# Graph layers of a transformer decoder on eight cores: order of ScalarE's work, a first head in halves, folds and ternary parts at other places

### What does this kernel compute?

```python
x = _layernorm(x + linear_attention(x))             # stage A
x = _layernorm(x + gat(ctx_512, adj=x))             # stage B, two graph layers
x = _layernorm(x + silu(x @ w1q) * (x @ w3q) @ w2q) # stage C, weights ternary_quant(w)
x = _layernorm(x + causal_attention(x))             # stage D
x = _layernorm(x + latent_cross_attention(x, ctx))  # stage E
x = _layernorm(x + top2_of_8_experts(x))            # stage F

def gat_layer(x, adj, W, a_self, a_neigh, b):       # 8 heads, 256 nodes, twice
    feat = einsum('nf,hfo->hno', x, W)
    e = einsum('hno,ho->hn', feat, a_self)[:, :, None] + einsum('hno,ho->hn', feat, a_neigh)[:, None, :]
    e = leaky_relu(e, 0.2) + -1e10 * (1.0 - adj)[None, :, :]
    alpha = softmax(e, axis=-1)
    return elu(einsum('hnm,hmo->hno', alpha, feat) + b[:, None, :])   # heads side by side
```

### What does the change do?

ScalarE moves a turned head ahead of the step's exponential instead of behind it. Head 8, the first of layer two, has its two halves of edge sums in two banks, with slopes and extreme by halves. All units are divided by VectorE and GpSimd together (before: all but 9, 10 and 12). The ternary parts are made at other places. The fold product ("c", 2) moves from the causal turns to the end of stage B, so that each causal turn has one fold beside it instead of two; the second half of ("c", 1) goes from the last turn of layer two to behind `nodes_back(0)`. Counts of fillers change. In stage A the edge sums of heads 0 and 1 follow the output projection, and the mask is made tile by tile.

```diff
-        FOLDS = [("b", 0), ("b", 1), ("c", 0), ("c", 1), ("e", 0), ("e", 1), ("e", 2), ("e", 3), ("k", 0), ("k", 1),
-                 ("k", 2), ("c", 2), ("c", 3), ("k", 3)]
+        FOLDS = [("b", 0), ("b", 1), ("c", 0), ("c", 1), ("c", 2), ("e", 0), ("e", 1), ("e", 2), ("e", 3), ("k", 0), ("k", 1),
+                 ("k", 2), ("c", 3), ("k", 3)]
         FOLD_SIZE = {"b": 16, "c": 8, "e": 4, "k": 4}
         FOLD_ORDER = [(f, i) for f, (product, _) in enumerate(FOLDS) for i in range(FOLD_SIZE[product])]
-        FOLD_B, FOLD_Q, FOLD_O = 2, 13, 8
-        FOLD_BANKS = (5, 7, 5, 7, 5, 7, 7, 0, 7, 0, 5, 0, 0, 5)
-        FOLD_BESIDE = [0, 0, 4, 4, 4, 0, 3, 3, 6] + [4] * 4 + [0, 4, 4]
-        FOLD_BESIDE_D = 2
-
-
-        PART, BY_GPSIMD = 2 * HP // 3, (2, 3, 4, 7, 8)
-        TERNARY_BESIDE = {(0, 10): (0,), "nodes": (2,), "rows": (1,), (1, 1): (3,), (1, 3): (4,), (1, 10): (5,), "normalised": (6,)}
+        FOLD_B, FOLD_Q, FOLD_O = 2, 13, 9
+        FOLD_BANKS = (5, 7, 5, 7, 5, 7, 5, 7, 0, 7, 0, 5, 0, 5)
+        FOLD_BESIDE = [0, 0, 4, 4, 4, 0, 3, 3, 6] + [4] * 4 + [0, 4, 0]
+        FOLD_BESIDE_D = 1
+
+
+        PART, BY_GPSIMD = 2 * HP // 3, (1, 3, 4, 7, 8)
+        TERNARY_BESIDE = {(0, 10): (0,), "nodes": (1,), "rows": (3,), (1, 1): (4,), (1, 10): (2,), "normalised": (5,)}
...
-        DIVIDED_BY_BOTH = (*range(GH + 1), GH + 3, *range(GH + 5, UNITS))
+        DIVIDED_BY_BOTH = tuple(range(UNITS))
...
-        EDGE_BANKS = (0, 1, 6)
-
-
-        KEEP_BUSY_A = (10, 1, 8)
-        KEEP_BUSY = (6, 4, 5, 11)
+        EDGE_BANKS, HALF_BANK = (0, 1, 6), 3
+
+
+        KEEP_BUSY_A = (12, 1, 8)
+        KEEP_BUSY = (5, 4, 5, 11)
         KEEP_BUSY_E = (2,)
 
-        KEEP_BUSY_B = [3, 4] + [1] * 3 + [0, 1, 1] + [0, 2, 1, 1] + [1, 0, 1, 2]
-
-        KEEP_BUSY_SEAM = (2, 1, 3, 7)
+        KEEP_BUSY_B = [3, 4, 2, 2, 1, 0, 1, 1] + [0, 2, 1, 1] + [1, 0, 1, 0]
+
+        KEEP_BUSY_SEAM = (3, 4)
+        LAST_C = FOLD_ORDER.index((4, 0))
...
-                node_features(0)
                 pe.wait_ge(ld["ident"], 16)
                 for t in range(TT):
+                    node_features(0, (t,))
                     pe.wait_ge(a_tok_done, t + 1)
                     ps = claim(2 + t, (at_done, t + 1))
                     for c in range(DC):
                         last = transpose(ps[:, c * P:(c + 1) * P], a_tok[:, t, c * P:(c + 1) * P])
                     last.then_inc(at_ps, 1)
-                    edge_sums(t)
...
-                for n in range(2, GH):
+                for n in range(GH):
...
+                    if n == GH and s == 1:
+                        to = claim(HALF_BANK, (b_lr, n + 1))[:, s * S:(s + 1) * S]
                     pe.matmul(to, sel_r[:, h, :], trow[:, :], start=True, stop=False)
                     last = pe.matmul(to, trow[:, s * P:(s + 1) * P], sel_r[:, GH + h, :].unsqueeze(1).broadcast_to([TR, TT, P]),
                                      start=False, stop=True)
+                    if n == GH and s == 0:
+                        last.then_inc(b_half_z, 1)
...
-                        keep_busy(claim(2), KEEP_BUSY_SEAM[2])
+                        keep_busy(claim(2), KEEP_BUSY_SEAM[0])
                         edge_sums(first)
                         edge_sums(first + 1)
                         node_features(1)
@@ -593,21 +599,21 @@
                             gat_mix(2 * l)
                     if l == 0:
                         node_rows(1, 0)
-                        keep_busy(claim(5), KEEP_BUSY_SEAM[0])
                     else:
                         nodes_back(0)
-                        keep_busy(claim(3), KEEP_BUSY_SEAM[0])
+                        fold(LAST_C - 4, LAST_C)
                     gat_mix(2 * l + 1)
                     if l == 0:
                         fold(folds_before(GH), folds_before(GH + 1))
-                        keep_busy(claim(3), KEEP_BUSY_SEAM[1])
                         node_rows(1, 1)
                     else:
-                        keep_busy(claim(3), KEEP_BUSY_SEAM[3])
+                        keep_busy(claim(3), KEEP_BUSY_SEAM[1])
+                        fold(LAST_C, LAST_C + 4)
                         nodes_back(1)
                 weight_sums(1)
-                fold_piece(4)
+                fold(LAST_C + 4, LAST_C + 8)
                 fold_piece(5)
+                fold_piece(6)
...
                 node_rows(0)
-                node_features(0)
                 for t in range(TT):
                     act.wait_ge(at_ps, t + 1)
                     copy(at[:, :, t * P:(t + 1) * P], bank[2 + t][:, 0:D].rearrange("p (c n) -> p c n", c=DC)).then_inc(at_done, 1)
-                slopes(0)
-                slopes(1)
+                node_features(0)
                 weight_abs(0)
-                for n in range(2, 5):
+                for n in range(5):
...
+            def slopes_by_halves(n):
+
+                act.wait_ge(b_exp, n - GH + 1)
+                for s, (summed, sloped) in enumerate(((b_half_z, b_half_lr), (b_z, b_lr))):
+                    act.wait_ge(summed, n + 1 if s else 1)
+                    act.activation(nl[:, n % GH, s * S:(s + 1) * S], bank[HALF_BANK if s else EDGE_BANKS[n % 3]][:, s * S:(s + 1) * S], ACT.Prelu,
+                                   alpha=1.0 / LRELU).then_inc(sloped, 1)
...
-                        slopes(GH)
+                        slopes_by_halves(GH)
                         slopes(GH + 1)
                     for k in range(GH + LAG):
                         n = l * GH + k
+                        if k >= LAG and k - LAG < GH and by_act(n - LAG):
+                            move_turned(n - LAG)
                         if k < GH:
                             act.wait_ge(b_e, n + 1)
                             if n >= 4:
@@ -1000,20 +1014,20 @@
                         for h in (SLOPES_AFTER.get(k, ()) if l == 0 else range(k + 2, min(k + 3, GH))):
                             slopes(l * GH + h)
                         if 2 <= k < GH + 2:
-                            for f in range(4):
+                            for f in range(3):
                                 if folded_at(f) == n - 2:
                                     fold(f)
                         if k == GH - 1:
                             node_exp(2 * l)
-                        if k >= LAG and k - LAG < GH and by_act(n - LAG):
-                            move_turned(n - LAG)
                         if n == 8 and l == 0:
                             weight_abs(1)
+                    if l:
+                        fold(3)
                     node_exp(2 * l + 1)
                 weight_abs(2)
                 table(ACT.Silu)
-                fold(4)
-                fold(5)
+                for n in (4, 5, 6):
...
-                    if k in (4, 8):
-                        fold(11 + k // 8)
+                    if k == 8:
+                        fold(12)
...
+                    if L == 0:
+                        dve.wait_ge(x_ready, t + 1)
+                        link(dve.tensor_scalar(mask[:, t, :], X[:, t, :], 1.0, -1e10, ALU.subtract, ALU.mult))
...
-                dve.wait_ge(x_ready, TT)
-                link(dve.tensor_scalar(mask[:], X[:], 1.0, -1e10, ALU.subtract, ALU.mult))
...
-                dve.wait_ge(b_lr, n + 1)
+                dve.wait_ge(b_half_lr if n == GH else b_lr, 1 if n == GH else n + 1)
                 if n >= 4:
                     dve.wait_ge(b_exp, n - 3)
                 for s in range(TT):
+                    if n == GH and s == 1:
+                        dve.wait_ge(b_lr, n + 1)
...
-                    if k < 2:
-                        ternary_part(7 + k)
+                    ternary_part(6 + k)
...
-                    for part in (2, 3, 4):
+                    for part in (1, 3, 4):
```

More of the change, by code:

```diff
@@ L175, in build_decoder @@
         lw_ps = sem("lw_ps")
+        b_half_z, b_half_lr = sem("b_half_z"), sem("b_half_lr")
         warm_ready = sem("warm_ready")
@@ L250, in under @@
         def under(part):
-            return (early if part < 7 else ptb_flat)[:, part % 6 * PART:(part % 6 + 1) * PART]
+            return (early if part < 6 else ptb_flat)[:, part % 6 * PART:(part % 6 + 1) * PART]
         def moved(rule, by_dve, by_scalar, n):
@@ L460, in node_rows, with node_features @@
                     last.then_inc(tr_ps, 1)
-            def node_features(l):
-                ps = claim(4, (ft_done, l + 1))
-                for t in range(TT):
+            def node_features(l, tiles=range(TT)):
+                ps = claim(4, (ft_done, l + 1)) if 0 in tiles else bank[4]
+                for t in tiles:
                     nodes = slice(t * P, (t + 1) * P)
@@ L471, in node_features @@
                                              start=(c == 0), stop=(c == DC - 1))
-                last.then_inc(ft_ps, 1)
+                if TT - 1 in tiles:
+                    last.then_inc(ft_ps, 1)
             def edge_sums(n):
@@ L631, in stage_c @@
                         turn_context()
```

(18 more changed lines are left out.)

### Where does the old version spend its time?

How to read it: one execution, slowest core, us unless ns; L and a number is a source line. 1 busy time by engine, 2 the same in 40 slices (tenths; PEclk the granted TensorE clock), 3 DMA queues, 4 the chain that set the end, 5 groups by cost and what they waited for, 6 DMA issues and landing times.

```text
span 180.0 us, 3007 instructions; the slowest of 8 cores (176.1 to 180.0 us)
## 1 busy us (share of the span) xinstructions
PE 163.9 (91%) x1042; PEld 122.3 (68%) x1042; DVE 98.1 (55%) x311; ACT 86.7 (48%) x242; POOL 47.5 (26%) x69
## 2 busy tenths in 40 slices
PE   6699999899999998889997999999998789999990
PEld 5387897768688885577866777876865556465660
DVE  1035488964789993745553779623487614611213
ACT  2022659757279965716652277832565510521220
POOL 2040023531955640495020144211133301000001
PEclk9999999859999999999999999999999999999997
DMA  6999999998000710200699500063000000000000
GB/s 109 241 343 258 231 293 432 257 326 283 25 0 0 285 69 0 87 7 0 165 358 314 216 2 4 0 197 153 4 0 2 0 4 0 0 0 0 0 0 29
DMA packets 5683, 21.11 MB, mean 117 GB/s; under 512 B 1253, under 2 KB 2277, under 8 KB 5093
## 3 DMA queue, kind: packets, MB, share of 16 engines
q1 hardware_dynamic: 5669, 20.93, 37.7%
HBM read 20.80 MB, written 0.13 MB: 116 GB/s over the span
## 4 chain that ended last, share of the span: by engine, by line
PE 53%; issue 18%; DVE 11%; ACT 8%; DMA 4%; POOL 2%; POOLq 0%; SPq 0%; DVEq 0%; ACTq 0%
PE bank L345 8%; PE bank L350 5%; PE bank L626 4%; DMA wa<-wa_dram 4%; PE bank L549 4%; PE bank L510 3%; ACT pb L992 3%; PE bank L694 2%; PE bank L542 2%; PE bank L805 2%; PE bank L556 2%; PE bank L721 2%; DVE nl L1222 2%; PE bank L672 2%; ACT pb L1090 2%
## 5 line engine op out<-in xcount | busy, mean ns | idle before, releaser
L350 PE MATMUL bank<-warm 128*128 128x512 f32 x82 | 28.2, 459 | 3.3 <-DVE warm L1175 1.4
L345 PE MATMUL bank<-ident_block,pb 128*128 128x128 f32 x128 | 21.3, 291 | 2.4 <-ACT pte L890 1.4
L1454 POOL TENSOR_TENSOR rstd<-mean_var,minus_half 128x1 f32<-128x1 f32 x9 | 5.2, 583 | 68.9 <-DVE mean_var L1162 68.9
L350 PEld LDWEIGHTS bank<-warm 128*128 128x128 f32 x82 | 16.1, 208 | 8.1 <-ACT ptb L890 1.6
L345 PEld LDWEIGHTS bank<-ident_block,pb 128*128 128x128 f32 x128 | 15.2, 149 | 9.0 <-issue 3.0
L1460 POOL TENSOR_SCALAR pb<-pb,sum_b 128x256 f32<-128x256 f32 x19 | 14.5, 767 | 16.6 <-DVE sum_b L1146 13.5
L992 ACT ACTIVATE pb<-nl,nmax_b 128x256 f32<-128x256 f32 x32 | 16.0, 505 | 4.2 <-DVE nmax_b L1222 4.2
L1222 DVE CUSTOM_DVE_ANT_0 nl<-nl,ft_mask 128x256 f32<-128x256 f32 x32 | 13.8, 473 | 0.5 <-ACT nl L946 0.2
L1427 DVE SCALAR_TENSOR_TENSOR ptb<-bank,combine,ptb 128x256 f32<-128x256 f32 x8 | 3.9, 484 | 14.0 <-ACT ptb L1113 14.0
L1046 ACT ACTIVATE pb<-fold_qr,nmin_d 128x256 f32<-128x256 f32 x16 | 8.0, 502 | 5.4 <-DVE nmin_d L1350 5.4
L1090 ACT ACTIVATE pb<-bank,nmax_e 128x256 f32<-128x256 f32 x16 | 7.5, 477 | 4.9 <-DVE nmax_e L1386 4.9
(11 more groups left out here) (193 smaller groups left out, 347.4 us busy)
## 6 DMA issues: line engine op xcount, KB each, us to landing
raw<-ffn_dram SPq DMA_DIRECT2D x3, 768.0 KB, 19.9
fold_o<-moe_dram SPq DMA_DIRECT2D x3, 768.0 KB, 7.2
raw<-moe_dram SPq DMA_DIRECT2D x3, 768.0 KB, 9.8
fold_q<-m_q_dram SPq DMA_DIRECT2D x1, 2048.0 KB, 27.7
fold_o<-m_o_dram SPq DMA_DIRECT2D x1, 2048.0 KB, 25.4
fold_kcq<-m_kcq_dram SPq DMA_DIRECT2D x1, 1536.0 KB, 18.8
fold_q<-moe_dram SPq DMA_DIRECT2D x2, 768.0 KB, 5.1
fold_kcq<-wd_qkv_dram SPq DMA_DIRECT2D x1, 1280.0 KB, 5.7
```

Source lines behind the costliest of these rows:

```text
L345: return pe.transpose(dst, src, ident[:])
L350: pe.matmul(b[:], warm[:, 0:P], warm[:], start=True, stop=True)
```

### How fast was the old version?

| | |
|---|---|
| time, median of 3 runs | 181.25 us (181.02 to 181.48) |
| profiled execution, its own time | 181.74 us |
| span of its slowest core | 180.0 us |
| spans of the eight cores | 176.1 to 180.0 us |
| busy on core 0: TensorE, VectorE, ScalarE, GpSimd | 163.9, 98.1, 86.7, 47.5 us |
| chain that ended last, by engine | PE 53%, issue 18%, DVE 11%, ACT 8%, DMA 4%, POOL 2% |

### What happened to the run time?

Change in run time: -3.3%.

The changed kernel takes 175.18 us (175.06 to 175.37, 4 runs) against 181.37 for the kernel before: ratio 0.967, 95% interval 0.9634 to 0.9706.

A forecast was written before the change was run, and what follows sets the result against it. The slowest core's chain and its TensorE's granted clock were taken to bound the time. Work terms of 2.6 us, less 0.6 for queues, plus 1.1 for the clock, gave 3.1: 181.25 to 178.2 us, range 176.2 to 180.6.

The forecast's parts named there:

- last turn of layer two: End of layer two: four folds (0.84 us) leave, and they and eight more return in place of fillers; net gain 0.4 us.
- the first projection at half rate: Stage A, key projection: the forecast sum has no term for it or for the two added fillers.
- The order of moves and exponentials: Layer one: copy of a turned head ahead of the exponential removes 0.74 us TensorE idle; credited only through the clock.
- The clock of layer one: Layer one: core 0 loses 2.3 us at 1.2 GHz; even chance the dip goes on most cores, about 1.1 us.
- Stage A otherwise: Stage A: earlier output projection, counted together with the mask by tiles at 0.2 us.
- First head of layer two in halves: Start of layer two: slopes by halves let the minimum start about 0.4 us sooner; counted 0.4 us.
- Shared division: Layer two: one head's division, 1.78 us on GpSimd alone, falls to about 0.9 shared with VectorE; counted 0.5 us.
- Causal turns: Causal stage: one of two folds (0.59 us a turn) leaves each of eight turns, up to 2.4 us; counted 1.1.
- the lump of 0.6 us for queues: Deduction from the summed gains: 0.6 us that queues on ScalarE and VectorE may take back.
- the terms at full clock: All work terms on the chain, without the clock term: 2.6 us gained, less 0.6 for queues.
- The strongest way to the other side: Seams and causal turns: fewer fillers drop TensorE's clock somewhere new, 2.3 us or more, ending about 182; slower overall 0.10.

### Why was the prediction right in its direction and too small by half?

The direction held, the time did not: 6.2 us came off where 3.1 were forecast. The main cause of the outcome is that TensorE ran late or slow in stage A and in layer one of the graph, on the slowest cores most of all, and no longer does. The kernel before with only ScalarE's moves ahead of the exponentials, twelve fillers instead of ten before the first projection and one more filler in turns 2 and 3 took 178.16 us against 181.36, 3.2 of the 6.2 us by medians (1.3 to 3.7 by the interval of the ratio). The second part is the last turn of layer two: with its four folds and two fillers put back, the changed kernel's layer two was 1.36 us longer. Two steps failed, and both are terms put at nothing: the idle behind ScalarE's copies at full clock (1.1 us), and the first projection at half rate (1.3 us on the slowest core). Step by step:

- **The order of moves and exponentials was credited with clock only; this step failed.** The prediction had it remove an idle of 0.74 us ahead of the slow matmuls and gave it 1.1 us by the clock, nothing by itself. At full clock TensorE waited 0.7 and 1.0 us for those copies in layer one. The order alone made that layer 1.1 us shorter on every core at full clock (17.7 to 16.6 us), and put back in the changed kernel it cost 1.06. In layer two it was worth nothing (19.0 us either way).
- **The clock of layer one: mechanism borne out, size halved.** I gave an even chance, 1.1 us of 2.3. In the kernel before layer one was 2.1 us longer on core 0, whose granted clock there was 0.83, with a stretch at 0.50 (1.2 GHz). Such a stretch came on 3 of 16 cores where the moves stood behind and turns 2 and 3 had one filler, and on none of 40 with the moves ahead. With the moves behind but two fillers it came on none of 8. The executions without a trace point the same way: among the cores with a mean clock above 0.95, a mean of 0.975 to 0.977, that of the two cores with the stretch, stands on 9 of 98 of the kernel before, and on none of 128 with the moves ahead (30 of these with one filler) and none of 14 with the moves behind and two fillers. Which of the two holds the clock is therefore open; that the longer idle behind the copies alone does it was only argued.
- **The first projection at half rate was counted at nothing; this step failed too.** The prediction took core 4 of the kernel before (177.7 us, clock 1.000) as the core at full clock, and its sum has no term for the two added fillers. But that core ran the eight matmuls of its key projection in 3.62 us, where core 2, whose weights came at the same time, took 1.97; the four cores that had neither this nor the stretch in layer one ended at 176.1 to 176.6 us. With ten fillers the key projection took 3.4 to 3.6 us on three of eight cores, with twelve 1.9 to 2.0 on all eight of the changed kernel; over all traces it was 5 of 16 cores against 2 of 48. It matters most where the weights come late, and those cores set the time: the latest start of the queries' product with keys and values went from 17.3 to 15.9 us. The Trainium skill ("TensorE: Matmul & The Clock Gate", Part 1) says that the engine is throttled by default and activity releases it. On core 4 the first ten fillers took 4.63 us, 0.46 each, and eight in a row at 23.9 us 2.00, 0.25 each, which agrees. The granted clock reads 1.00 in both, but the first record of it in that trace stands at 10.93 us, so the value ahead of that is no measurement.
- **Stage A otherwise:** the output projection ahead of the edge sums gave 0.56 us, against the 0.2 forecast. This is read from the traces; no run undid it.
- **First head of layer two in halves:** 0.4 us forecast, 0.39 measured, also by the traces alone; a ternary part changed its place beside it.
- **Shared division: wrong sign.** Half a microsecond was counted because GpSimd's 1.78 us stood on the chain. With those three heads (9, 10 and 12) back on GpSimd alone, layer two of the changed kernel was 0.67 us shorter, 16.94 against 17.61. VectorE, with 15.97 us of work in 17.60 and 0.3 us of waits, had become the limit there, and each shared division puts a third of a microsecond on it.
- **Last turn of layer two: right mechanism, term too small.** 0.4 us net was forecast for folds and fillers together; putting back this one turn's part cost 1.36, and the stretch behind it, where those folds went in place of fillers, did not grow (17.35 us to stage C's output product before, 17.31 after). The whole of layer two from its first exponential gave 1.4 us, in spite of the shared division; so without that it is 2.06. The 0.7 us beyond the last turn no run undid; one ternary part fewer beside the early heads is the likely source, not shown.
- **Causal turns:** 1.1 us forecast of 2.4, 0.45 measured. The 2.4 halved the 0.59 us of two folds, but the one that is left takes 0.36, so a turn loses 0.23 and eight turns at most 1.8. The reason for less was named, that exponentials and divisions then become the wait, and the chain after does run in part over VectorE and GpSimd; but it is mostly VectorE's minimum and copy.
- **A loss was not seen.** A third ternary part in stage C's loop stands on VectorE, and TensorE waits 0.56 us for the last part before the output product goes on: that stretch went from 5.36 to 6.18 us. Only the lump of 0.6 us for queues stood in the sum for it and for the shared division together. The trace shows the wait and its releaser; no run undid it.

Summed, the terms at full clock come to 3.3 us (2.6 less 0.6 forecast), the clock of layer one to 2.1 (1.1 forecast), the first projection to 1.3 (none forecast). That is for the two profiled executions, 180.0 and 173.3 us. That the terms at full clock miss together by no more than 1.3 us is in part luck: the 1.1 us put at nothing and the 1.0 us too little for the last turn stand against a division with the wrong sign, the loss in stage C and causal turns worth less than half. The strongest way to the other side, a fall to the lower clock at a new place, did not come: in all four executions of the changed kernel the cores' mean clocks are 0.991 to 1.000.

### What carries over to other kernels?

A wait of the fullest engine for a copy that stands behind longer work in another engine's queue can be worth most of its length at full clock: here 1.1 of 1.7 us, and in layer two, where the same order was changed, nothing. Before a core is taken as the undisturbed one, its first matmuls need a look, as a mean clock of 1.000 hid 1.65 us here. Before moving work from one engine to another because it stands on the chain, look at the busy share of the receiver in that very stretch: 1.37 us of GpSimd on the chain was cheaper than a third of a microsecond more per head on a VectorE that is 91% busy. With eight cores, the time is the worst of them: what only some cores suffer in each execution (a late load met by a slow engine, a stretch at half clock) counts in full.

### What did the runs show of the hardware?

- An idle of only 0.74 us stood ahead of a fall to half clock (0.50, 1.2 GHz) on cores 0 and 6 of the kernel before; the other six had the same idle and kept 1.00. Nothing in these traces tells the two from the six.
- Whether the first projection runs at full rate differs from core to core too. With ten fillers it took 1.97 us when it began at 7.51 us on one core and 3.62 when it began at 7.57 on another. The first record of the clock (1.00) stands at 6.59 us in the trace of the one and at 10.93 in that of the other. Where that record falls inside the projection, the time is in between: 2.67 us when it began at 5.87 and the record came at 7.46.
- On one chip the granted clock fell to 0.81 at 93 to 102 us, on all eight cores or on some, in most executions. In the trace with the moves alone ahead, cores 2 and 3 were at 0.81 from 100 to 170 us and the other six at 1.00. The Trainium skill ("TensorE: Matmul & The Clock Gate", Part 1) tells of a limit of 13/16, 0.8125, once three cores of a die run dense matmuls. The number agrees, but here two cores alone had it. On another chip the kernel before, with all eight cores busy, kept a mean of 0.975 or more on every core in all seven executions, while the changed kernel with the last turn of layer two put back had means of 0.875 to 0.882 on four cores in one of its five executions and of 0.56 to 0.76 on all eight in another.
